# One constant bf16 product behind each group of f32 products in a segment sum, and 64 in front of the stage

**Profiler page.** The page is one execution under the profiler, slowest core; times in us unless marked ns, Lnnn a source line. Parts: engine busy times, 40 slices in busy tenths (PEclk is TensorE's granted clock), DMA queues, the critical chain, the costliest instruction groups (busy, mean ns, idle before and its releaser), DMA issues.

```text
span 7252.8 us, 126959 instructions
## 1 busy us (share of the span) xinstructions
PE 4430.8 (61%) x23195; PEld 3999.6 (55%) x23196; DVE 3198.0 (44%) x15358; ACT 1352.0 (19%) x4288; POOL 5197.6 (72%) x5767
## 2 busy tenths in 40 slices
PE   4666666666666666666666779999733333333333
PEld 3555565555565565555555669999533333333333
DVE  5444444444444444444444466666523232323232
ACT  2222222222222222222222234344200000000000
POOL 2777777777777777777777766666277777777776
PEclk8667666667666667766667685555555555555555
DMA  5222222222222222222222213333111111111111
GB/s 152 44 46 43 43 43 43 43 42 43 43 43 42 43 42 42 43 42 42 43 42 42 41 35 73 73 73 70 26 14 14 14 14 14 14 14 14 14 14 20
DMA packets 1109382, 290.36 MB, mean 40 GB/s; under 512 B 992782, under 2 KB 1058701, under 8 KB 1108518
## 3 DMA queue, kind: packets, MB, share of 16 engines
q1 hardware_dynamic: 954950, 91.76, 10.4%
q0 software_dynamic: 153824, 183.68, 10.3%
q10 hardware_dynamic: 384, 12.94, 0.5%
HBM read 223.49 MB, written 82.32 MB: 42 GB/s over the span
## 4 chain that ended last, share of the span: by engine, by line
POOL 59%; issue 27%; DVE 6%; PE 4%; DVEq 2%; DMA 1%; POOLq 0%; ACT 0%; ACTq 0%; SPq 0%
POOL records L622 21%; POOL ring L676 20%; POOL ring L612 18%; DVE acc L1254 3%; DVEq L331 1%; PE bank L1009 1%; DVE oht L1325 1%; DVE ohd L1325 1%; DVEq L1254 1%; PE bank L942 0%; PE bank L1034 0%; DMA ring<-records 0%; DMA t_rows<-cmb 0%; PE bank L943 0%; PE bank L845 0%
## 5 line engine op out<-in xcount | busy, mean ns | idle before, releaser
L622 POOL DMA_INDIRECT records<-rec,pos x1664 | 1649.5, 991 | 528.4 <-issue 509.3
L676 POOL DMA_INDIRECT ring<-h_rows,didx x1568 | 1491.7, 951 | 596.8 <-issue 477.6
L612 POOL DMA_INDIRECT ring<-t_rows,sidx x1568 | 1519.8, 969 | 484.5 <-issue 482.1
L942 PE MATMUL bank<-ring,ident 128*128 x3328 | 1095.8, 432 | 1254.7 <-DMA ring<-t_rows,sidx 1250.4
L942 PEld LDWEIGHTS bank<-ring,ident 128*128 128x128 f32 x3328 | 869.3, 320 | 1310.1 <-issue 1309.8
L1064 PE MATMUL bank<-ring,ohd 128*128 x1664 | 376.2, 402 | 1282.4 <-POOLq L686 1281.9
L1064 PEld LDWEIGHTS bank<-ring,ohd 128*128 128x128 f32 x1664 | 362.8, 331 | 1295.7 <-issue 1295.7
L1263 DVE TENSOR_TENSOR prod<-bank,q_row 128x392 f32<-128x392 f32 x416 | 235.6, 566 | 1897.1 <-PE bank L958 1897.0
L943 PE MATMUL bank<-w,cmb 113*128 113x128 f32 x3328 | 1027.0, 411 | 0.0
L1254 DVE TENSOR_TENSOR acc<-acc,bank 128x65 f32 x3328 | 733.0, 220 | 525.0 <-issue 272.1
L1254 DVE TENSOR_TENSOR xs<-xs,bank 128x32 f32 x1664 | 304.3, 183 | 1391.1 <-PE bank L1064 1375.6
(11 more groups left out here) (211 smaller groups left out, 6524.1 us busy)
## 6 DMA issues: line engine op xcount, KB each, us to landing
ring<-records SPq DMA_DIRECT2D x104, 536.0 KB, 4.2
rec_i<-by_d_sd SPq DMA_DIRECT2D x1664, 1.0 KB
cmb<-by_d_ea SPq DMA_DIRECT2D x1664, 8.0 KB
records<-rec,pos POOLq DMA_INDIRECT x1664
ring<-t_rows,sidx POOLq DMA_INDIRECT x1568
ring<-h_rows,didx POOLq DMA_INDIRECT x1568, 2.4
by_d_ea<-in_ea ACTq DMA_DIRECT2D x8, 1579.0 KB, 18.4
t_rows<-cmb SPq DMA_DIRECT2D x26, 256.0 KB, 2.2
```

Source lines behind the costliest of these rows:

```text
L612: nc.gpsimd.indirect_dma_start(out=ring[:, m * W + r * U + u, :], out_offset=None, in_=t2_rows, in_offset=bass.IndirectOffsetOnAxis(ap=sid ...
L622: nc.gpsimd.indirect_dma_start(out=records, out_offset=bass.IndirectOffsetOnAxis(ap=pos[:, r, u:u + 1].bitcast(U32), axis=0), in_=rec[:, r ...
L676: nc.gpsimd.indirect_dma_start(out=h2g[:, w * W + t, :], out_offset=None, in_=h2_rows, in_offset=bass.IndirectOffsetOnAxis(ap=didx[:, k, t ...
L942: nc.tensor.matmul(p, ident[:, :], ring[:, bass.ds(at[u], 1), :].rearrange("p a c -> p (a c)"), start=True, stop=False)
```

**Old kernel.**

| | us |
|---|---|
| time, median of 3 runs (lowest to highest) | 7264.3 (7257.42 to 7270.29) |
| the profiled execution's own time | 7254.8 |
| its span in the trace | 7252.8 |
| PE busy in the span | 4430.8 (61%) |
| DVE busy | 3198.0 (44%) |
| POOL busy | 5197.6 (72%) |
| first to last product of the sums by source | 4343.1 to 5135.1 |

**Reference program.**

```python
edge_index = jnp.stack([src, dst])
h = jnp.maximum(_layernorm(x, axis=-1), 0.0)
x = x + _L0_gnn_ref(h, edge_index, edge_attr_16, ...)
h = jnp.maximum(_layernorm(x, axis=-1), 0.0)
x = x + _L1_gnn_ref(h, edge_index)

# _L0_gnn_ref
past, future = (edge_index[0], edge_index[1])
flow_fwd = jnp.concatenate([x[future], x[past], edge_attr], axis=1)
flow_bwd = jnp.concatenate([x[past], x[future], edge_attr], axis=1)
flow_processed = _mlp(jnp.concatenate([flow_fwd, flow_bwd], axis=0), Wf1, bf1, Wf2, bf2)
flow_total = jax.ops.segment_sum(flow_processed, jnp.concatenate([future, past], axis=0), num_segments=x.shape[0])
return _mlp(flow_total, Wn1, bn1, Wn2, bn2)

# _L1_gnn_ref
row, col = (edge_index[0], edge_index[1])
return jax.ops.segment_sum(x[col], row, num_segments=x.shape[0])
```

**Patch.** A helper issues products of the constant bf16 identity with 512 columns of the bf16 tensor `h3`, which no longer changes in this stage. They write bank 1, which nothing in this stage reads, and signal no semaphore. One product follows the four f32 products of each group, behind the instruction that signals the group's sums as ready. Behind the waits at the front of the stage, and ahead of the first group, 64 of them are issued.

```diff
+            def stream(n):
+                for _ in range(n):
+                    nc.tensor.matmul(pb[1][:, :], ident_h[:, :], h3[:, :, :].rearrange("p b f -> p (b f)")[:, 0:512], start=True, stop=True)
+
             def sum_records(i, first, last):
                 for w in range(SW):
...
                         ins.then_inc(ssum_ready, 1)
+                        stream(1)
             pe.wait_ge(relu_ready, NI * R)
             pe.wait_ge(acc_done, NI * R)
+            stream(STREAM_FIRST)
             rounds_of(pe, NI // SW, sum_records)
...
+STREAM_FIRST = 64
```

**Forecast.** DVE set the pace before; at the low clock PE would become the bound, 0.7 to 1.2 us more per window times 104, 73 to 125 us, taken as 98. Likeliest 7362 us, range 7252 to 7395; slower 0.70.

**Effect.** The edit cost 0.65% of the run time.

| | before | changed |
|---|---|---|
| median, us | 7267.4 (7246.79 to 7272.17, 10 runs) | 7312.78 (7292.05 to 7315.3, 9 runs) |
| ratio, 95% interval | | 1.0065 (1.0053 to 1.0076) |
| profiled execution, us | 7254.8 | 7316.45 |
| first product of the stage's first group to the last one's, us | 4343.1 to 5135.1: 792.0 | 4350.5 to 5188.3: 837.8 |

The changed kernel is slower by 45 us in the medians, a ratio of 1.0065. The direction was forecast; 98 us were, and the size is less than half of that.

What follows compares the result with a forecast made beforehand.

Steps and rivals of the forecast that it cites:

- PE looks nearly full and isn't what sets the pace: Sums by source: PE busy 186.55 of 200 us but needs 6.4 us a window; DVE's 7.46 us sets the pace.
- A product of 512 columns costs 0.42 us at the low clock: Product added behind each group: 0.42 us, from 0.32 for 392 columns, making a group 2.02 us and a window 8.1.
- The clock rises in front and doesn't last: The 64 front products should raise PE's clock; it falls again, with PE busy only about 1.0 in 1.9 us.
- The front hides in the wait for the first one-hots: Ahead of the stage, the 64 products fit mostly into 18 us in which PE waits for the first one-hots.
- At the high clock a group takes about 1.0 us: In the sums by source at full clock, a group takes about 1.0 us and all added work is hidden.
- Register loads between windows add 0.2 to 0.7 us to the sum of 8.1: Between windows at the low clock, register loads bring a window from 8.1 to some 8.3 to 8.8 us.
- A faster PE could return 17 us at most: Sums by source: average window 7.62 us against DVE's 7.46, so at most 0.16 x 104 = 17 us to gain.
- with a held clock 7250 us: Rival: constant products hold 2.4 GHz through the stage, DVE runs alone, time 7250 us; faster was given 0.13.

**Why the prediction was right in direction and wrong in size.**

The main cause: a bf16 product of 512 columns behind each group, at TensorE's low clock, lengthens PE's window from 6.8 us of work (two groups in 3.41 us before, from 4346.59 to 4350.01) to 8.11, over the 7.62 us that the rest of the stage needs, and (8.11 - 7.62) x 104 = 51 us, less 4.8 for the opening groups at the high clock, is 46. The stage was measured 45.8 us longer, and inside its windows DVE now waited for PE at the first add of a group (0.36 and 0.70 us in two groups that follow each other), where before it waited 0.23 us for its own add. Without the products in front the stage was 50.6 us longer and the kernel 0.68% slower; with 256 columns instead of 512, 1.81 us for a group, stage and kernel took what they took before.

Point by point:

- **"PE looks nearly full and isn't what sets the pace."** Right. PE was busy 93% of the stage before. With products of 256 columns added it was busy 197.46 of 200 us and the stage still took 791.8 us, 792.0 before. The busy share counts pipeline time: a record is shown 0.42 us long (median, L1009), while 16 of them follow each other in 3.41 us, 0.21 each (4346.59 to 4350.01, at 0.50). The count of an unhindered stretch (25 in 5 us) came near to that: a group took 1.71 us and a window 6.8 where the forecast has 1.6 and 6.4, both below 7.62.
- **"A product of 512 columns costs 0.42 us at the low clock."** Right: the front's weight loads start 0.43 us apart at clock 0.50 (below), and at 1.00 its products came 47 in 10 us, 0.21 us each (4340 to 4350). That is 1.2 columns a ns at 0.50 and 2.4 at 1.00, and these two paces are what the recorded texts call 1.2 and 2.4 GHz. A group took 2.03 us, of which the product held 0.43 (4615.01 to 4615.44).
- **"The clock rises in front and doesn't last."** Right in what happened, unproven in its reason. That the products would raise the clock was the author's estimate, and it rose while they ran: 0.50 from 4334 to 4339, 1.00 from 4340 to 4360. It fell in the group that began at 4362.63 (0.73 from 4362 to 4365), behind gaps of 1.05 and 0.84 us in which PE waited for one-hots of DVE and POOL. PE busy 195.78 of 200 us did not bring it back. The reason given, that a slice of 5 us with PE busy 4.07 us was enough for a fall, is not borne out: slices beside it in the edge stage, busy 4.15 (4265 to 4270) and 4.22 us (4285 to 4290), stood at 1.00, and with three products behind each group the clock stayed there with PE busy 169.34 of 200 us. What tips it stays open, so the forecast's most important choice was in part lucky.
- **"The front hides in the wait for the first one-hots."** Right: from the edge stage's last product to the stage's first it took 19.3 us before (4323.8 to 4343.1) and 19.5 changed (4331.0 to 4350.5). With the front alone the stage took 791.0 us.
- **"At the high clock a group takes about 1.0 us."** An estimate of the author's, a little low: the changed kernel's second group took 4352.80 - 4351.65 = 1.15 us. It makes no difference, as four of them are 4.6 us.
- **"Register loads between windows add 0.2 to 0.7 us to the sum of 8.1."** This step failed, and it made the forecast twice too large: 98 us, from 0.94 for a window, where 0.49 was measured. No row stood behind the term, and no run shows it: in its place the runs showed windows of 8.11 us, four groups of 2.03. Without it the same sum gives 51 us. The idle time that PE showed before the change is, by the page, mostly a wait for another engine:

```profile
L1009 PE MATMUL bank<-ring,ohd 128*128 x1664 | 381.6, 421 | 63.2 <-POOL ohd L656 62.5
L1009 PE MATMUL bank<-ring,oht 128*128 x1664 | 382.4, 418 | 6.4 <-issue 6.4
```

  62.5 us over 104 windows are 0.60 us for each, in which PE waited for POOL. Once PE was the slower one, POOL was ahead of it and the gap closed, to 5.3 us of waits for POOL in all; such a gap was no term of a sum in which PE was the bound. After the change the same two lines read:

```profile
L1013 PE MATMUL bank<-ring,ohd 128*128 x1664 | 371.8, 402 | 12.5 <-issue 7.1
L1013 PE MATMUL bank<-ring,oht 128*128 x1664 | 372.5, 402 | 7.0 <-issue 6.0
```

  Their issue time, 13.1 us in all, is 0.13 for a window, and it is not enough to show in the window's period.

- **"A faster PE could return 17 us at most", and with a held clock 7250 us.** The bound was true and its likely value was not named: nothing. DVE takes about 7.46 us for only three windows of four: at each turn of its loop of four windows it pauses 2.0 us in place of the usual 1.2, which is 0.8 / 4 = 0.2 us for a window, and four windows take 30.66 us (4620.39 to 4651.05), 7.67 for one. The 792 us from first to last product, over 104, come out slightly lower, at 7.62. So the 0.16 us between 7.46 and 7.62 is DVE's own, and no reserve. The trace of before names PE for that pause, but it has the same length and number at both levels of the clock: in 200 us, 6 times and 12.0 us at 0.50, and 6 times and 12.0 us at 1.00 under another name. With three products behind each group and the clock at 1.00 nearly throughout, the stage took 794.0 us and the kernel 1.0010 (0.9999 to 1.0021) of the time before. So a held clock earned nothing here. With two products, in a stretch at clock 1.00 in which PE needed only 5.1 us for a window, DVE's windows still took 7.48 and 7.43 us. By the traces it is DVE's chain of adds, with its pauses, that each window waits for; that before the change PE is not what it waits for is shown, while no run shortened DVE's work to show the rest.

The front's weight loads at the low clock, by their timeline:

```profile
4334.26 0.15 PEld L1001 LDWEIGHTS bank<-h,ident_h 128*128 128x128 bf16 x1 [0.28 <-issue]
4334.69 0.15 PEld L1001 LDWEIGHTS bank<-h,ident_h 128*128 128x128 bf16 x1 [0.28 <-issue]
```

What stays open: with the 64 products in front alone the kernel took 1.0016 (1.0007 to 1.0026) of the time before though its stage did not grow. The stretch between the stage and the first gather took 106 to 125 us in the seven profiles, with the mean of its 512-column f32 records between 0.76 and 1.09 us, so by the level of the clock there: it was 106 us at a mean of 0.68 and 0.69, 116 and 117 at 0.57 and 0.59, and 125 at 0.50. What sets that level in one execution was not tried.

**What to carry to other kernels.**

Before an engine is made faster, or is given more to do, compare periods and not busy shares: the pace of its records in an unhindered stretch against the period of the chain that repeats. The slack is the difference, the price is only what goes over it (a product of 0.21 us behind each group cost nothing here, one of 0.43 cost 46 us). Idle time that was a wait for another engine went away here when the engine itself became the bound (62.5 us of waits for POOL before, 5.3 after), so it was no term of the sum.

A pause of another engine that has the same length, count and total at both levels of TensorE's clock (here 2.0 us, 6 times and 12.0 us in 200) is no wait for TensorE, even where the profile puts TensorE beside it.

**What the runs showed of the hardware.**

- Busy time in the records did not tell which way the clock stood. The stage stood at 0.50 with PE busy 186.55 of 200 us (before) and 197.46 (256 columns), and at 1.00 with PE busy 169.34 (three products of 512 columns). In the kernel before it stayed at 0.50 through the stage (4343 to 5131, PE busy 737.42 of 788 us), and with 256 columns from 4350 to 5130 (busy 770.03 of 780), so by these runs a PE that looks full in the profile need not be at the high level.
- The f32 products of 65 columns ran at 0.20 to 0.21 us for a record at the low clock (eight in 1.60 us, from 4613.41 to 4615.01, in the changed kernel, 16 in 3.41 before). At the high one it was 0.10 to 0.12: eight in 0.93 us from 4351.65 to 4352.58 there, and eight in 0.84 us from 4436.92 to 4437.76 with two products behind each group. The ratio is 1.7 to 1.9, not quite 2.
- The clock fell though TensorE was never idle for long. In the changed kernel it fell some 13 us behind the stage's first product (at 1.00 from 4359 to 4362, at 0.73 from 4362 to 4365, at 0.50 from there), and the longest idle time of TensorE in between was 1.05 us.
